# Exponentials of an attention block: one evaluation on ScalarE, with the fp16 high half rounded on Pool

**Profile.** One profiled execution on the slowest core, in us unless ns is written; L12 is line 12 of the kernel. 1 busy time (PEld: TensorE's weight loads), 2 busy tenths in 40 slices (PEclk: granted clock), 3 DMA queues, 4 the chain that ended last, 5 costly groups with the idle time before them and its releaser, 6 DMA issues.

```text
span 203.1 us, 3376 instructions
## 1 busy us (share of the span) xinstructions
PE 151.7 (75%) x1264; PEld 114.0 (56%) x1264; DVE 143.3 (71%) x360; ACT 94.7 (47%) x129; POOL 42.9 (21%) x41
## 2 busy tenths in 40 slices
PE   0453004555796976996487799999999999999992
PEld 0240004244695766995375377767666666777661
DVE  0486554449999999899949858777798555666561
ACT  2129004884699995894434522236423332222220
POOL 1000000119978557696200000000000000000000
PEclk9999555555588555698555999999999999999997
DMA  6967857500389200120000120000000100000001
GB/s 152 299 248 184 179 141 156 139 10 0 113 178 243 87 3 0 55 53 0 5 0 0 55 52 0 3 0 2 0 3 0 52 0 3 2 0 0 5 0 52
DMA packets 7641, 12.55 MB, mean 62 GB/s; under 512 B 3976, under 2 KB 5768, under 8 KB 6952
## 3 DMA queue, kind: packets, MB, share of 16 engines
q1 hardware_dynamic: 7176, 11.49, 21.6%
q10 hardware_dynamic: 448, 0.84, 1.6%
HBM read 9.71 MB, written 2.62 MB: 61 GB/s over the span
## 4 chain that ended last, share of the span: by engine, by line
PE 54%; DVE 24%; DMA 14%; issue 5%; ACT 1%; SPq 0%; ACTq 0%
PE ps L982 15%; PE ps L957 7%; PE ps L959 7%; PE ps L958 7%; DMA QS<-qd 6%; DMA qd<-QT 5%; DVE wl L618 4%; PE ps L880 4%; DVE mx L582 4%; PE ps L970 3%; DMA x_sb<-x 3%; PE ps L896 2%; PE ps L866 2%; DVE Sm L583 2%; PE ps L862 1%
## 5 line engine op out<-in xcount | busy, mean ns | idle before, releaser
L494 ACT ACTIVATE egu<-ps,winv 128x512 f32<-128x512 f32 x34 | 23.4, 688 | 50.8 <-PE ps L959 50.7
L799 DVE SCALAR_TENSOR_TENSOR egu<-ps,winv,egu 128x512 f32<-128x512 f32 x34 | 25.4, 748 | 19.2 <-ACT egu L494 19.2
L982 PEld LDWEIGHTS ps<-eds,egu 128*128 128x128 f32 x272 | 35.4, 192 | 6.2 <-DVE egu L807 1.6
L982 PE MATMUL ps<-eds,egu 128*128 128x128 f32 x272 | 36.3, 276 | 0.5 <-DVE egu L807 0.5
L957 PE MATMUL ps<-xh,wh 128*128 128x512 f16 x68 | 26.1, 384 | 0.0
L958 PE MATMUL ps<-xl,wh 128*128 128x512 f16 x68 | 26.0, 383 | 0.0
L959 PE MATMUL ps<-xh,wl 128*128 128x512 f16 x68 | 26.0, 383 | 0.0
L359 POOL TENSOR_TENSOR Pl<-KS,Ph 128x616 f16<-128x616 f32 x16 | 22.0, 1377 | 14.2 <-ACT KS L403 13.5
L807 DVE TENSOR_TENSOR egu<-egu,ps 128x512 f32<-128x512 f32 x32 | 21.9, 684 | 1.1 <-PE ps L970 0.3
L402 ACT ACTIVATE Ph<-Sm,bias 128x616 f16<-128x616 f32 x16 | 13.1, 818 | 10.0 <-DVE Sm L583 10.0
L880 PE MATMUL ps<-ch,Ph 128*77 128x128 f16 x128 | 14.1, 276 | 4.4 <-POOL Pl L359 1.9
(11 more groups left out here) (116 smaller groups left out, 238.9 us busy)
## 6 DMA issues: line engine op xcount, KB each, us to landing
QS<-qd SPq DMA_DIRECT2D x2, 1152.0 KB
KS<-kd SPq DMA_DIRECT2D x6, 231.0 KB
egu<-eg SPq DMA_DIRECT2D x1, 1088.0 KB, 7.6
egu<-eu SPq DMA_DIRECT2D x1, 1088.0 KB, 9.6
eds<-ed SPq DMA_DIRECT2D x1, 1088.0 KB, 11.8
qd<-QT SPq DMA_DIRECT2D x2, 384.0 KB, 6.4
x_sb<-x SPq DMA_DIRECT2D x4, 128.0 KB, 5.4
od<-QT SPq DMA_DIRECT2D x2, 256.0 KB, 2.0
```

Source lines behind the costliest of these rows:

```text
L494: nc.scalar.activation(sg[:, n % 2], ps[:, n % 2, :], ACT.Silu, scale=winv[:, 0:1]).then_inc(silu_ready, 1)
L799: i = nc.vector.scalar_tensor_tensor(out=up_dst[:, m % 2], in0=ps[:, 2 + m % 2, :], scalar=winv[:, 1:2], in1=sg[:, m % 2], op0=ALU.mult, o ...
L982: last = mm(ps[:, 6, P * r:P * (r + 1)], hw[:, n % 2, P * r:P * (r + 1)], eds[:, u], start=(at == 0 and r == 0), stop=(at == UNITS - 1 and ...
```

**Timings so far.**

| what | value |
|---|---|
| time, median of three | 204.6 us |
| the profiled execution's own time | 204.91 us |
| its span | 203.1 us |
| granted TensorE clock, mean | 0.809 |
| busy PE / DVE / ACT / Pool | 151.7 / 143.3 / 94.7 / 42.9 us |
| L402, exponential to fp16, 16 times | 13.1 us, 818 ns each |
| L403, exponential to fp32, 16 times | 13.0 us, 811 ns each |
| L359, Pool's subtract, 16 times | 22.0 us, 1377 ns each |

**Task.**

```python
def _L0_xattn_ref(x, y, wq, wk, wv, wproj):
    q, k, v = x @ wq.T, y @ wk.T, y @ wv.T           # reshaped to (b, 16, s, 8)
    scores = jnp.einsum('bhqd,bhkd->bhqk', q, k) / jnp.sqrt(jnp.float32(hd))
    scores = jnp.where(mask, -jnp.inf, scores)       # mask: key index above query index
    attn = jax.nn.softmax(scores, axis=-1)
    return jnp.einsum('bhqk,bhkd->bhqd', attn, v)... @ wproj.T
...
x = x + _L0_xattn_ref(_layernorm(x), ctx_1024, ...)
x = x + _L0_ffn_ref(_layernorm(x), ...)              # sigmoid gate, 2 of 4 groups, top 8 experts, shared expert
```

**Patch.** ACT writes only P32. Pool copies P32 into Ph, with a cast to fp16, waits for that copy, and subtracts as before. ACT's wait for `pT_psum` goes, since it no longer writes Ph; Pool had that wait already.

```diff
+        high_ready = sem("high_ready")
...
                 if t >= BUF:
                     pool.wait_ge(pT_psum, t - BUF + 1)
+                nc.gpsimd.tensor_copy(Ph[:, t % BUF], P32[:, t % BUF]).then_inc(high_ready, 1)
+                pool.wait_ge(high_ready, t + 1)
                 nc.gpsimd.tensor_tensor(Pl[:, t % BUF], P32[:, t % BUF], Ph[:, t % BUF], ALU.subtract)\
                     .then_inc(low_ready, 1)
...
                 act.wait_ge(scores_used, t + 1)
                 if t >= BUF:
-                    act.wait_ge(pT_psum, t - BUF + 1)
                     act.wait_ge(low_ready, t - BUF + 1)
                 b = t % BUF
-                nc.scalar.activation(Ph[:, b], Sm[:, b], ACT.Exp, bias=bias12[:, 0:1], scale=SCALE)
                 nc.scalar.activation(P32[:, b], Sm[:, b], ACT.Exp, bias=bias12[:, 0:1], scale=SCALE)\
                     .then_inc(exps_ready, 1)
```

**Outcome.** Change in run time: +2.0%.

The changed kernel takes 208.61 us (median of four runs, 206.62 to 209.07) against 204.41 us: a ratio of 1.0201, 95% interval 1.0121 to 1.0280. Run again as the first experiment it took 207.68 us against 204.72, a ratio of 1.0144, interval 1.0079 to 1.0208. It is slower by 3.0 to 4.2 us; both intervals exclude no change, and neither excludes a loss of under 2%. A median here is over all runs of a kernel, while a ratio and its interval leave out the slow runs, those over 1.5% above the fastest of the same kernel.

The account below looks back on a forecast made before the run. The prediction held that no single engine bounds all of attention, with DVE busiest and TensorE the limit later. Its sum was 204.6 + 1 + 3 = 208.6 us; it predicted 208.4 us, range 205.2 to 212.0.

Parts of the forecast that it names:

- was not the limit: Attention groups: ACT gives up one 0.81 us exponential per group, about 13 us of busy time, but did not bound them.
- Pool's cast costs 0.88 us: Attention groups on Pool: the added 616-element cast, estimated from a 512-element one at 0.73 us, adds 14 us over 16 groups.
- the low half of group 11: Pool's last output before the projection: slack 2.3 us, now ending near 89.2 us, just when its transposes want it.
- a term of 1 us: Up to the projection: a dearer cast or early waiting pushes it out by 0.5 to 1.5 us, summed as 1.
- three to four links of the layernorm's inverse square root: Behind the projection: three to four DVE waits for Pool instructions of 0.9 to 1.4 us, less ACT's relief: 3 us.
- The rule as the forecast put it: Layernorm chain: small DVE operations with both sides in SBUF do not run while Pool does; 1.16 us against 0.16.
- Nothing later absorbs it: From the router on: it follows from the delayed layernorm, and TensorE is then the limit, so the delay stays.
- 1 + 3: The summed losses: 1 us for the later projection and 3 us for waits in the layernorm chain behind it.

**Why the forecast was right, and where its terms were off.**

The main cause: the change adds a Pool instruction of 0.74 us to each of the 16 groups, Pool and DVE exclude each other for part of DVE's operations, and DVE's small operations on the critical path then wait until the Pool instruction under way ends. With the cast added alone, and ScalarE's two exponentials kept, the kernel took 207.28 us against 204.18 (ratio 1.0165); with ScalarE relieved alone it took 205.36 us, no measurable change (ratio 1.0020, interval 0.9979 to 1.0060). The full change took 208.61 and, in a second series, 207.68 us, against 204.41 and 204.72. So the added cast is shown to be the cause. The waits of DVE, read from the traces, are about half of the loss: 1.3 of 2.4 us in the first trace of the full change and 1.95 of 4.1 in the second; what the rest is made of follows.

*ScalarE gives up 13 us of busy time, but was not the limit.* Right that it was not the limit. Its busy time fell by 10.2 us (back-to-back exponentials overlap in the trace), and its idle time before a group's first exponential rose from 10.0 to 16.4 us, of which 16.3 us is waiting for DVE's shifted scores.

*Pool's cast costs 0.88 us, so Pool becomes continuously busy and the low half of group 11 comes just in time, or late by 0.5 to 1.5 us.* This step failed, in size and in mechanism. The cast took 0.70 us undisturbed and 0.74 on average. Pool was busy 91% of the stretch, still idled 1.28 us ahead of group 10, and finished that low half at 89.72 us, while its transposes started at 91.29. What set the projection instead was the way of the first half's attention output through DRAM, which the forecast left out: the last division of that half (group 7), a store (2.0 to 2.3 us), a load (4.1 to 5.4 us). The stretch up to the projection grew by 0.7 us in one trace and by 2.3 in the other, against a term of 1 us. Part of the larger figure is the same exclusion again: the division took 1.28 us instead of 0.27, behind a Pool subtract. The division also started 0.3 us later, and the rest, 1.0 us, is the load. In the first trace the 0.7 us is a later start of the division. That start, counted from the first row maximum, was 0.3 to 0.7 us later than before in all five traces with the cast in the groups ahead of it, and 0.4 and 1.0 us earlier in the two without, so a small early cost of the cast is likely real; by which wait it arises was not followed. With ScalarE relieved and no cast the division took 0.88 us as well in the one trace, so such a meeting does not need the cast.

*Behind the projection, small DVE operations with both sides in SBUF do not run while Pool does, and three to four links of the layernorm's inverse square root wait for it: 3 us.* Right in mechanism, too large in size. In the first trace three extra links waited (they took 1.07, 0.55 and 0.60 us where 0.16 was needed) and the normalised rows lost 0.47 us to the last group's cast; the one stall that was there before (1.16 us) shrank to 0.29. In the second two links waited (0.55 and 1.20 us). The stretch from the projection to the transposes grew by 1.34 and 1.45 us, but 0.5 us of the second figure is the projection itself: TensorE had stood idle 1.99 us for the load, the granted clock fell from 1.00 (2.4 GHz) to 0.50 (1.2 GHz), and it took 1.67 us instead of 1.16. With the cast added and both exponentials kept, the stretch grew by 1.32 us, all of it such waits; with ScalarE relieved and no cast, no link waited, and it was 0.98 us shorter than before. The rule as the forecast put it is too wide: the layernorm's `BATCH_NORM_STATS2` goes from SBUF to SBUF and did not wait (1.01 us for four, with Pool at work or idle). That the collision is late and local was shown by splitting the cast over the groups: in groups 10 to 15 alone it cost 0.74% (206.17 us) and lengthened that stretch by 1.65 us; in groups 0 to 9 alone the time stayed (205.22 us, ratio 0.9992) and the stretch did not grow. The forecast took a whole Pool instruction for each wait, 0.9 to 1.4 us; one already under way costs only its rest, 0.4 to 1.0 us each, and the stall that was there before was to be taken off.

*Nothing later absorbs it.* Right: from the routing weights' transposes to the end all eight traces lie between 87.83 and 87.91 us. A term that was not in the sum is 0.36 us ahead of them. The first unit's matmuls there ran at a granted clock of 0.50 (1.2 GHz) over 114.4 to 117.0 us, against a mean of 0.68, partly at 2.4 GHz, over 110.6 to 112.9 before. It goes with ScalarE's half of the change and not with Pool's: the stretch took 15.98 to 16.07 us in the four traces in which ScalarE evaluates one exponential in every group, also in the one without the cast (a long execution, 207.12 us), and 15.66 or 15.67 us in the four others, also with the cast added in every group. Why is not shown.

So 208.4 us (the sum itself gave 208.6) came close, and in part by luck: its terms were 1 + 3 and turned out to be 1.5 + 1.4 + 0.4 on the average of two traces, one too small, one too large and one missing. The profiled pair alone would have misled in another way: 1.77 of its 4.2 us was a DMA landing late, ahead of anything changed. The split over the groups does not add up in its medians, about 0.5 and 1.5 us against 3.0 to 4.2 for both, though the intervals are too wide to say that it cannot. The stretch up to the projection varied from 46.3 to 49.3 us among kernels and runs, with the alignment of the division against Pool and with the length of the store and the load; how much of that the full change makes likelier is left open.

Which DVE operations wait was narrowed by moving two scratch tiles of the chain into PSUM. Operations with at most one SBUF input and PSUM on the other side ran in 0.16 to 0.20 us beside a working Pool; the square, with both inputs in SBUF and its output in PSUM, took 0.76 and 1.15 us, to the end of a Pool instruction. The kernel took 206.53 us, 1.15 us under the changed one's 207.68 with overlapping intervals. The Trainium skill, page "SBUF — State Buffer", section "Who interferes with whom", has this as a port pair that DVE and GpSimd share under an exclusive lock, which a DVE instruction with two SBUF inputs contends for, as does a one-source SBUF to SBUF instruction in a 2-port mode. The traces agree: an SBUF to SBUF `tensor_scalar` of four elements took 1.07 us, to the end of a Pool instruction, and the row maxima, read from PSUM, took 0.78 to 0.80 us in every group with Pool at work or not.

**What to carry to other kernels.**

Before moving work from ScalarE to Pool, look at which DVE operations on the critical path read SBUF twice, or go from SBUF to SBUF: each of them can be made to wait for the rest of a Pool instruction, up to 1.0 us here, so a small chained computation of 0.16 us links was the most exposed part of this kernel, whatever Pool's busy share said. Idle time on Pool can be what a neighbour lives on. Follow each chain that feeds the critical path, transfers too: the forecast missed the store and load ahead of the projection. And cut two traces at the same events before reading the difference of their spans: here 1.8 of 4.2 us belonged to a transfer that the change never touched, and the same kernel's second trace did not have it.

**What the runs showed of the hardware.**

- A Pool cast of 616 fp32 elements per partition to fp16 took 0.70 us undisturbed; one of 512 to bf16, 77 partitions, took 0.72 to 0.73. Estimating by elements from the second gave 0.88 and was 25% too high.
- The exclusion depends on DVE's inputs as well as its output: an output in PSUM did not free an operation with two SBUF inputs (0.76 and 1.15 us against 0.17).
- `BATCH_NORM_STATS2` from SBUF to SBUF did not wait: four took 1.01 us beside Pool's work at 94.88 us and 1.01 us at 7.02 us, where Pool was idle.
- The small load back from DRAM (256 KB, CT<-od) stood in the chain of waits with 4.1 to 5.4 us, though nothing about it differs between the kernels; the store ahead of it took 2.0 to 2.3 us, and once 4.08.
- After 1.99 us of idleness TensorE's granted clock fell, during the projection, from 1.00 (2.4 GHz) to 0.50 (1.2 GHz), and the eight matmuls took 1.67 us instead of 1.16. With 0.21 us of idleness ahead of them it stayed at 1.00.
